# Cross-attention and a mixture of experts on one core: expert 0's weights split late in the tile phase, constants of the first steps put elsewhere, rare blocks' tests nested

**Profile.** How to read it: one execution, slowest core, us unless ns; L and a number is a source line. 1 busy time by engine, 2 the same in 40 slices (tenths; PEclk the granted TensorE clock), 3 DMA queues, 4 the chain that set the end, 5 groups by cost and what they waited for, 6 DMA issues and landing times.

```text
span 585.5 us, 14038 instructions
## 1 busy us (share of the span) xinstructions
PE 526.1 (90%) x3389; PEld 453.2 (77%) x3390; DVE 345.4 (59%) x810; ACT 261.4 (45%) x524; POOL 250.7 (43%) x426
## 2 busy tenths in 40 slices
PE   2888899999998639999998999999999999999992
PEld 2577688888877428888887888887888888888882
DVE  3478888889785446543468456338443365385631
ACT  1517666667563223232375354336332363365420
POOL 3024345454545474564433535453543434432222
PEclk9959888999897658999999999999999999999997
DMA  8250100101010047621101455360162101530000
GB/s 262 73 230 2 37 20 18 37 21 34 19 38 25 30 154 133 210 101 38 47 27 36 149 191 202 97 206 27 40 201 93 45 27 45 152 129 29 20 18 26
DMA packets 21370, 48.10 MB, mean 82 GB/s; under 512 B 8320, under 2 KB 13058, under 8 KB 21203
## 3 DMA queue, kind: packets, MB, share of 16 engines
q1 hardware_dynamic: 13107, 33.55, 17.8%
q0 software_dynamic: 7360, 13.19, 7.6%
q10 hardware_dynamic: 864, 0.91, 0.6%
HBM read 39.30 MB, written 9.39 MB: 83 GB/s over the span
## 4 chain that ended last, share of the span: by engine, by line
PE 76%; DVE 8%; issue 6%; ACT 3%; DMA 3%; POOL 3%; POOLq 0%; SPq 0%; DVEq 0%; ACTq 0%
PE psum L1339 18%; PE psum L1341 17%; PE psum L1340 17%; PE psum L1388 5%; PE psum L1209 5%; PE psum L1225 4%; PE psum L1204 2%; PE psum L1290 2%; PE psum L1249 2%; DVE s_max L867 2%; PE psum L1243 1%; PE psum L1358 1%; DMA x_sb<-in_x 1%; ACT tT L768 1%; DVE s_sb L873 1%
## 5 line engine op out<-in xcount | busy, mean ns | idle before, releaser
L1339 PE MATMUL psum<-split_w,tb_hi 128*128 x288 | 118.0, 410 | 6.4 <-issue 5.9
L1341 PE MATMUL psum<-split_w,tb_lo 128*128 x288 | 113.8, 395 | 0.0
L1340 PE MATMUL psum<-split_w,tb_hi 128*128 x288 | 113.6, 394 | 0.0
L1339 PE MATMUL psum<-split_w,aT_hi 128*128 x288 | 84.3, 293 | 3.1 <-DVE aT_lo L1150 3.0
L687 POOL DMA_INDIRECT out_x<-o_sb,add_at x36 | 36.5, 1013 | 110.3 <-DVE o_sb L1142 106.7
L1340 PE MATMUL psum<-split_w,aT_hi 128*128 x288 | 81.4, 283 | 0.0
L1341 PE MATMUL psum<-split_w,aT_lo 128*128 x288 | 81.3, 282 | 0.0
L1150 DVE TENSOR_TENSOR aT_lo<-psum,aT_hi 128x512 fp32r<-128x512 f32 x72 | 46.3, 685 | 57.3 <-ACT aT_hi L813 57.3
L843 DVE TENSOR_TENSOR split_w<-split_w (+1 forms) x48 | 56.0, 1219 | 31.9 <-ACT split_w L792 31.9
L1339 PEld LDWEIGHTS psum<-split_w,tb_hi 128*128 128x128 f32 x288 | 54.9, 191 | 18.3 <-issue 8.6
L1341 PEld LDWEIGHTS psum<-split_w,tb_lo 128*128 128x128 f32 x288 | 54.7, 190 | 11.7
(11 more groups left out here) (178 smaller groups left out, 953.3 us busy)
## 6 DMA issues: line engine op xcount, KB each, us to landing
split_w<-in_experts SPq DMA_DIRECT2D x28, 768.0 KB
split_w<-in_experts SPq DMA_DIRECT2D x1, 3072.0 KB
x_sb<-in_x SPq DMA_DIRECT2D x4, 512.0 KB, 9.3
z_rows<-rows SPq DMA_DIRECT2D x16, 128.0 KB, 1.7
out_x<-x_sb SPq DMA_DIRECT2D x16, 128.0 KB, 1.8
blk<-lists POOLq DMA_DIRECT2D x36, 1.0 KB, 2.0
rows<-z_rows,gather_at POOLq DMA_INDIRECT x36, 3.2
so_far<-out_x,add_at POOLq DMA_INDIRECT x36
```

The costliest lines, as they stand in the source:

```text
L1339: nc.tensor.matmul(dst, hi, w_hi, start=first, stop=False)
L1340: nc.tensor.matmul(dst, hi, w_lo, start=False, stop=False)
L1341: return nc.tensor.matmul(dst, lo, w_hi, start=False, stop=last)
```

**Old kernel.**

| | us |
|---|---|
| median of 3 runs | 583.76 (581.36 to 586.33) |
| the profiled execution | 587.11 |
| its span in the trace | 585.5 |
| TensorE busy | 526.1 (90%) |
| DVE busy | 345.4 (59%) |
| ACT busy | 261.4 (45%) |
| POOL busy | 250.7 (43%) |

**Computes.**

```python
x = x + xattn(layernorm(x), ctx, ctx, mask, Wq, bq, Wk, bk, Wv, bv, Wo, bo)
...
h = x' + layer_norm(x', ln1_g, ln1_b) @ attn_w.T      # x' = layernorm(x)
t = layer_norm(h, ln2_g, ln2_b)
top_vals, top_idx = top_k(t @ gate_w.T, 2)
rw = softmax(top_vals)
out = sum over e of comb[:, e] * (silu(t @ gate[e].T) * (t @ up[e].T)) @ down[e].T
x = x + h + out
```

**Modification.** Four edits. The two tables move the six high parts of expert 0 from steps 4 to 7 to steps 16 to 19, and the six low parts from steps 5 to 8 to steps 18 to 20. DVE's low parts go from behind the list positions to right behind `o_sb` (or behind `z`, in step 20, which has no `o_sb`). In step 3 `constants` and the moments of group 1 go ahead of `chunk_values`; bias piece 1 goes to the end of step 3, pieces 2 and 3 behind `o_sb` of steps 4 and 5. The tests of the rare blocks are nested: the test of block j + 1 stands inside the body of block j.

```diff
-FIRST_HIGH = {4: (0, 1), 5: (2,), 6: (3, 4), 7: (5,)}
-FIRST_LOW = {5: (0, 1), 6: (2,), 7: (3, 4), 8: (5,)}
+FIRST_HIGH = {16: (0,), 17: (1,), 18: (2, 3), 19: (4, 5)}
+FIRST_LOW = {18: (0, 1), 19: (2, 3), 20: (4, 5)}
...
-            for j in range(USUAL_BLOCKS, BLOCKS):
+            def from_block(j):
+
+                if j == BLOCKS:
+                    return
                 with eng.If(eng.value_load(present_tab[0:1, j:j + 1], min_val=0, max_val=1)):
                     for i in range(j, j + lag + 1):
                         body(Step(i // GATHERS, i % GATHERS, GATHERS), j)
+                    from_block(j + 1)
+
+            from_block(USUAL_BLOCKS)
...
                                             o_rec[:, t4[1], :].unsqueeze(2).to_broadcast([P, HEADS, HD]), ALU.mult).then_inc(o_done, 1)
+                if number_is(it, PROJ) or number_is(it, PROJ + 1):
+                    add_bias(number(it) - PROJ + 2)
+                if isinstance(number(it), int):
+                    for part in FIRST_LOW.get(number(it), ()):
+                        split(0, 0, (part,))
...
-                if isinstance(number(it), int):
-                    for part in FIRST_LOW.get(number(it), ()):
-                        split(0, 0, (part,))
                 if within(t4, TILES):
                     norm_apply(1, xf[:, t4[1], :], of(x1_sb, t4), t4, 0, xf_done)
...
                 if number_is(it, PV):
-                    chunk_values()
                     constants()
                     moments_x(1)
+                    chunk_values()
                     moments_x(2)
+                    add_bias(1)
                 if number_is(it, PV + 1):
                     moments_x(3)
-                if isinstance(number(it), int) and PV < number(it) <= PV + 3:
-                    add_bias(number(it) - PV)
```

**Forecast.** TensorE was 76% of the chain, with DVE pacing the early tile steps. Front 5.8 plus tail 3.4 minus drain 0 made 9.2 us, taking the median from 583.76 to 574.6 us; range 571.0 to 579.5.

**After the run.** The edit saved 1.4% of the run time.

| | before | changed |
|---|---|---|
| median of 3 runs, us | 583.76 (581.36 to 586.33) | 574.87 (574.17 to 576.0) |
| the profiled execution, us | 587.11 | 574.87 |
| its span | 585.5 | 573.3 |
| first product of the experts, in the span | 218.78 | 209.61 |
| start of the last scatter to the end of the span | 8.06 | 5.40 |

The medians differ by 8.9 us (forecast 9.2 less, 574.6; range 571.0 to 579.5). The ratio is 0.9858, 95% interval 0.9822 to 0.9894, which is 8.3 us less (6.2 to 10.4). The spans of the two profiled executions differ by 12.2, because the one before was 3.35 above its median and the one here is at it. Of the 12.2, 2.85 come before step 4 opens. Of these, 1.5 stand ahead of the first `s_max` (18.76 and 17.27), where nothing was edited: the execution before began more slowly.

What follows compares the result with a forecast made beforehand.

Steps and rivals of the forecast that it cites:

- Steps 5, 6, 7: Early tile phase, paced by DVE: splits and bias pieces leave, gains 1.7, 2.2 and 1.05 us, with TensorE's floor 9.5.
- Steps 8 and 9, 0.85 for the low clock: Tile phase, TensorE busy at a low granted clock: half of the time lost would come back, 0.85 us.
- the front: Tile phase, steps 5 to 9 in sum: gain 5.8 us, bounds 3.75 and 7.0.
- Steps 3 and 4, 0: Early tile phase: constants, moments and bias pieces 1 and 2 fit into DVE's waits, gain 0.
- The drain, 0: Steps 16 to 20: moved halves fit into waits of DVE and ACT, cost 0, bound 1.4 us.
- The port rival: Drain, step 20: splits hold up POOL's scatters of the lists, up to 1.4 us lost, 576.0; chance 0.08.
- The tail, 3.4: End of the program: with nested tests POOL's drain ends 3.34 us after its scatter, at 581.8, gain 3.4.
- The rival of the far jump on POOL: End: POOL's one branch over six blocks stalls 2.63 us, so the end gives 1.4, 576.6; chance 0.17.
- the rival of the fixed drain: End: POOL's drain ends where it ended before, tail gain 0, 578.0 us; chance 0.12.
- The slower rival: Steps 16 to 20: moved halves land on the path, 13.3 us against 9.2 gained, 587.9; chance 0.03.

Runs made afterwards that it cites:

- the parts alone: The kernel before with only expert 0's splits moved, 579.83 us; with only bias pieces, constants and moments moved, 581.97 us.
- the kernel's second trace: Trace of the changed kernel, unaltered, run once more: 575.11 us.
- the second set: The changed kernel, unaltered, timed once more beside the kernel before: 575.11 us, ratio 0.9844 (0.9813 to 0.9875).
- The two experiments on the drain: The changed kernel with all six low parts in step 20, 577.05 us; with the low parts of steps 18 to 20 at their old place, 580.21 us.

**Why the prediction held, term by term.**

- **Steps 5, 6, 7.** Forecast gains 1.7, 2.2, 1.05; the two profiled executions give 1.76, 2.60, 1.02. The mechanism is shown: the root at 0.58, `s_max` without its wait, TensorE's idle of 2.66 down to 0.37, and the parts alone give step 5 to the splits and 1.15 of step 6 to the bias piece. Over more executions the three steps last 33.80 and 32.19 with the old tile phase, and 28.4 with both edits in five traces and 29.3 in a sixth: 2.9 to 5.4, the term was 4.95. The floor of 9.5 for a step was too high: step 6 went to 9.10, which is where its extra 0.4 comes from. For the root, the Trainium skill, "SBUF — State Buffer", in "SBUF: two separate sides", has the ports as a lock held for a whole instruction. POOL's scatter of 3.28 agrees, since it ended 0.98 behind the splits. Step 19 doesn't agree: there two scatters that began ahead of a split lay across it, and neither they nor the split took longer. Who gets through where one split follows another, these traces leave open: the scatter of 3.28 did not, and beside six splits in a row two scatters took 1.87 and 1.84 and did.
- **Steps 8 and 9, 0.85 for the low clock.** They became shorter by 1.93, so the sum of the front was 7.3 and above the forecast's 5.8. But that was no gain of the change: steps 8 to 18 in sum last 108.45 and 108.46 with the old tile phase and 108.28, 108.25, 108.76, 107.48, 106.31 and 110.19 with the new. Stretches at 1.2 GHz come at TensorE-bound steps in either kernel, and where they come changes from one execution to the next. As far as these traces tell, this term should have been 0.
- **Steps 3 and 4, 0.** Right for step 4 in the profiled pair (11.70 and 11.59; 10.6 to 11.7 over all traces), and probably too low for step 3. Step 4 opens at 35.98, 36.16 and 36.05 in the three traces with the old order of step 3, and at 33.13 to 35.88 in the eleven with the new one, 1.4 earlier in the mean. Of this 0.6 stands ahead of the first `s_max`, where nothing was edited. Behind it the prediction had left out what the moved work did at its old place. Before, DVE had 5.5 us of work from the start of `v_chunks` to `o_rec`; with the nested tests alone `o_rec` came right behind it with no wait, so DVE paced. With the new order it waits for TensorE there in all eleven traces, and in six of them `o_rec` comes sooner than that, 4.7 to 5.4 behind the start of `v_chunks`; where TensorE's granted clock was lowest (0.50 to 0.53) it takes 6.0 in either order. `v_chunks` itself starts 6.87 to 7.39 behind the end of `v_heads`, which writes the values that go out and come back, and 7.40 to 7.61 in the old order; why the values land earlier is not shown.
- **The drain, 0.** Right, waits left of 1.36 and 1.06 in steps 18 and 20 where 1.0 to 1.3 was said; in step 19 it was 0.69, and 0.16 in the kernel's second trace, so there the cover was nearly used up. From `o_rec` of step 19 to the first product: 28.85 and 28.09 before, 27.3 to 28.7 changed. ACT's wait of 3.10 shrank by the two high parts, to 1.12. The port rival is out: scatters were held up, by up to 2.2, and POOL had the room.
- **The tail, 3.4.** It was 2.7, by 8.06 against 5.40; over four flat and six nested traces 8.06 to 8.39 against 5.17 to 6.14. What I took, 3.34 behind the scatter's instruction, is the value of the kernel without rare blocks, 4.37. I had left out that the end waits for the landing plus 1.6, and that the landing is late beside the fetches. The rival of the far jump on POOL was wrong in its place: POOL's branch took 0.05 and its drain began 0.4 behind it. The jump's price fell elsewhere. TensorE's took 3.36, off the path, and ACT's and DVE's drains began 2.6 and 2.75 behind their branches. The Trainium skill, "Runtime: NRT & Kernel Launch", in "Instruction fetch mechanics", has a taken branch out of the window stall until its page is fetched: so on three engines here, with no stall seen on POOL. The coincidence that I named in the rival of the fixed drain, POOL's drain ending with TensorE's last branch, was two bounds of one height; both went, so the rival's 0 did not come.
- **Sum.** By the traces the tile phase gave 4.4 in steps 5 to 7 on the mean and 0.4 in the drain, the tail 2.6, together 7.4, where the medians say 8.9 (the interval begins at 6.2) and the second set, by its ratio, 9.1. That the forecast met the median to 0.3 is in part luck: the clock's term was 0.85 too high and the tail's 0.7, and the stretch up to step 5, put at 0, is where the traces have it back. Step 5 opens at 47.2 to 47.8 in the three traces with the old order and at 45.5 in the mean of the six with all edits of the tile phase (44.4 to 46.7). That is about 2 us, more than the 1.5 that are missing; how much of it is the change and how much the executions, no experiment here separates.

The slower rival needed DVE's waits in the drain to be gone. The two experiments on the drain show what it would have been: by the medians 2 us where the waits were overrun, 5 us where the splits stood outside them; by the stretch from the opening of step 18 to the first product 2.9 and 5.2 more than the mean of the six traces with the splits in place (38.3).

**What to carry to other kernels.**

Work that is free to move costs least in a wait longer than itself: name the instruction that ends the wait, and put the work right ahead of it; a few lines further down in the same step the same work cost 5 us. A step's low clock that no idle time of another engine explains is not to be credited to a change, unless it stays away over several executions: sum over enough steps that the stretches can move around inside. An engine that waits in the one profiled execution may be the one that paces in the next: a term put at 0 by a wait of 0.44 us, as ahead of step 4, holds for that execution alone. At the end of a program look at every engine's last branch and drain; where two end together, both must be shortened, or nothing is gained.

**What the runs showed that I had not expected.**

- POOL's drain behind a scatter lasts 3.34 us at least, and ends no sooner than 1.60 behind SyncE's drain, which follows the landing (the eight rows of the table and six more traces, to 0.02).
- One far jump over all rare blocks cost TensorE 3.3 to 3.9 us in one branch (eight traces), and ACT and DVE 2.4 to 3.0; six jumps over one block each took TensorE 0.2 to 2.8 each.
- A scatter of POOL that began 0.05 behind the start of two subtractions of DVE waited for both; one that began 0.3 behind waited for the first alone; those that began ahead of one were not held up.
- A packet of 16 KB on DMA queue 8 follows the end of TensorE's far branch by 0.75 to 0.78 us in all eight traces that have it. With it beside the last scatter, the landing is 0.3 to 1.9 us later than in the traces without it.
